# Position pairs of an embedding tile taken 25 apart instead of side by side

**Profiler page.** How to read it: one execution, slowest core, us unless ns; L and a number is a source line. 1 busy time by engine, 2 the same in 40 slices (tenths; PEclk the granted TensorE clock), 3 DMA queues, 4 the chain that set the end, 5 groups by cost and what they waited for, 6 DMA issues and landing times. The chain is left out here.

```text
span 1753.6 us, 29344 instructions
## 1 busy us (share of the span) xinstructions
PE 1464.1 (83%) x9713; PEld 762.1 (43%) x9713; DVE 975.0 (56%) x2925; ACT 822.1 (47%) x1347; POOL 318.9 (18%) x322
## 2 busy tenths in 40 slices
PE   3435443879997979996899887999899899999998
PEld 1211111853334934442465554666466533333332
DVE  3231111148885178885677764999455555555554
ACT  1132222137673147775788873666433333333332
POOL 7777750000000000002000003333255100000000
PEclk9655555989998989997899996999899879999999
DMA  4899998210000200002000000111000000000000
GB/s 69 44 56 64 54 47 29 67 51 1 1 2 15 85 5 2 1 1 76 1 2 2 2 2 21 49 48 48 28 0 0 0 7 19 19 25 19 19 19 31
DMA packets 61345, 45.21 MB, mean 26 GB/s; under 512 B 10042, under 2 KB 54211, under 8 KB 61112
## 3 DMA queue, kind: packets, MB, share of 16 engines
q1 hardware_dynamic: 54840, 37.25, 15.1%
q0 software_dynamic: 6400, 6.57, 5.9%
HBM read 21.96 MB, written 6.81 MB: 16 GB/s over the span
## 5 line engine op out<-in xcount | busy, mean ns | idle before, releaser
L493 POOL DMA_INDIRECT e_rows<-in_item_emb_dram,e_ids x200 | 188.9, 944 | 63.2 <-issue 60.0
L812 ACT ACTIVATE f_g<-f_pf,gelu_b 128x400 f32<-128x400 f32 x256 | 139.1, 601 | 17.2 <-PE f_pf L756 15.2
L1657 DVE TENSOR_SCALAR x_hm<-x_pf,x_b 128x512 f32<-128x512 f32 x100 | 75.1, 751 | 120.5 <-PE x_pf L1560 120.5
L674 PE MATMUL c_po<-region,toep 100*100 (+3 forms) x1024 | 120.5, 279 | 24.9 <-PEq L449 14.1
L1616 ACT ACTIVATE x_hm<-x_pf,x_b 128x512 f32<-128x512 f32 x100 | 68.7, 687 | 132.8 <-PE x_pf L1560 132.8
L674 PEld LDWEIGHTS c_po<-region,toep 100*100 100x100 f32 (+1 forms) x1024 | 116.9, 175 | 28.5 <-issue 28.3
L756 PE MATMUL f_pf<-f_z,d1c 64*64 64x400 f32 x1024 | 117.7, 532 | 0.0
L1560 PE MATMUL x_pf<-x_xn,x_w1c 64*128 64x512 f32 x400 | 114.8, 651 | 0.0
L858 DVE BATCH_NORM_STATS2 f_stats<-conv_out 100x6 f32<-100x64 f32 x512 | 108.6, 220 | 0.0
L1567 PE MATMUL x_po<-x_hm,x_w 128*64 128x512 f32 x400 | 107.6, 620 | 0.0
L970 POOL TENSOR_TENSOR a_wbase<-a_wbase,ident 128x128 f32<-128x128 f32 x2 | 1.2, 622 | 570.7 <-DMA a_wbase<-in_r_base_dram 570.7
(11 more groups left out here) (257 smaller groups left out, 3119.0 us busy)
## 6 DMA issues: line engine op xcount, KB each, us to landing
toep<-lag_kernels SPq DMA_DIRECT2D x32, 314.1 KB
region<-e_x SPq DMA_DIRECT2D x100, 64.0 KB
out_dram<-x_outs SPq DMA_DIRECT2D x25, 256.0 KB, 2.0
r_wa<-expert_w SPq DMA_DIRECT2D x64, 64.5 KB, 1.8
r_wb<-expert_w SPq DMA_DIRECT2D x64, 64.5 KB, 1.8
e_rows<-in_item_emb_dram,e_ids POOLq DMA_INDIRECT x200
expert_w<-in_r_w_dram SPq DMA_DIRECT2D x1, 2193.0 KB, 8.1
e_dft<-in_dft_dram SPq DMA_DIRECT2D x1, 315.6 KB
```

The costliest lines, as they stand in the source:

```text
L493: pool.indirect_dma_start(rows[:, t % SLOTS, q * HID:(q + 1) * HID], None, D["item_emb"], bass.IndirectOffsetOnAxis(ap=ids[:, token:token ...
L674: mm = pe.matmul(po[k][bank][0:NJ, (2 * po_par + ch) * NB:(2 * po_par + ch + 1) * NB], toep[0:rows, k, 2 * bank + ch, a:a + SEQ - 1:2], G. ...
L812: act.activation(g[:, n % 2, 2 * ck + par, :], pf[2 * ck + par][:, 0:COLS], ACT.Gelu, bias=G.gelu_b[:, layer, ck:ck + 1]).then_inc(gelu_do ...
L1657: dve.tensor_scalar(hm[:, 1, ck, :], pf[1][:, :], b1[:, ck:ck + 1], 0.0, ALU.add, ALU.max).then_inc(relu1, 1)
```

**Starting point.**

| what | value |
|---|---|
| median of three runs | 1748.63 us (1746.66 to 1750.01) |
| the profiled execution: its own time, its span | 1755.39 us, 1753.6 us |
| mean granted TensorE clock | 0.888 of full speed |
| busy over the span: TensorE, VectorE, ScalarE, GpSimd | 83%, 56%, 47%, 18% |
| hardware queue q1, whole span | 54840 packets, 37.25 MB, 15.1% of 16 engines' span |
| `region` writes (line 474) | 100 of 64.0 KB, issued from 36.1 to 296.1 us |
| gathers (line 493) | 200, issued from 3.0 to 251.6 us, 0.944 us each, 0.30 us between them |
| ScalarE's waits at line 563 for `region` writes | 80.5 us, 13 times |

**Task.**

```python
x = item_emb[input_ids] + pos_emb[None, :, :]      # ids (128, 200), rows of 64 floats
x = _ln(x, ln0_w, ln0_b)
for l in range(2):
    f = jnp.fft.rfft(x, axis=1, norm='ortho')
    y = jnp.fft.irfft(f * w, n=seq_len, axis=1, norm='ortho')
    x = _ln(y + x, fln_w[l], fln_b[l])
    ...
```

**Change tried.** The tile `t` now takes the pairs `t`, `25 + t`, `50 + t` and `75 + t` instead of `4t` to `4t + 3`: in the gathers' token numbers, in the position embeddings that are added (four columns 25 apart), and in the partition that each write goes to. The sizes, the counts and the order of instructions and the waits are the same. `NT` is 25, `PAIR_TILE` is 4, `TILE_TOKENS` is 8.

```diff
                 def step(t, k):
                     sp.wait_ge(x0_ready, t + 1)
                     for q in range(PAIR_TILE):
-                        pair = t * PAIR_TILE + q
+                        pair = q * NT + t
                         sp.dma_start(G.bp[pair:pair + 1, :, :], x0[:, k, q * NB:(q + 1) * NB]).then_inc(stored[k], 16)
...
                     for q in range(TILE_TOKENS):
-                        token = t * TILE_TOKENS + q
+                        token = 2 * (q // 2 * NT + t) + q % 2
                         pool.indirect_dma_start(
...
                         dve.tensor_tensor(z[:].rearrange("p (j b) -> p j b", b=NB),
                                           pz[:, :].rearrange("p (j b) -> p j b", b=NB),
-                                          pos[:, ds(t * PAIR_TILE, PAIR_TILE)].unsqueeze(2).to_broadcast([128, PAIR_TILE, NB]),
+                                          pos[:, :].rearrange("p (q t) -> p q t", t=NT)[:, :, t].unsqueeze(2).to_broadcast([128, PAIR_TILE, NB]),
                                           ALU.add).then_inc(z_ready, 1)
```

**After the run.** Run time went down by 1.5%.

The kernel after takes 1723.07 us (median of four runs, 1720.10 to 1727.74) against 1749.32 us before (four runs, 1746.66 to 1750.82). The ratio is 0.9854, with a 95% interval of 0.9826 to 0.9882: 26 us or 1.5% faster, forecast 24. The two profiled executions differ by more, 1753.6 to 1718.2 us of span. Of the 8.3, 7.3 go with the granted TensorE clock, which differed between the two executions in three stretches that start and end with the same matmuls: from 1055.4 us on, 194.1 us at 0.92 of full speed before and 191.1 at 0.94 after; from 1412.4 us on, 332.1 at 0.99 and 329.2 at 1.00; and the last 9.1 us at 0.89 and 7.7 at 0.96. The medians, 26 us apart, do not ask for those 8 us.

A forecast was written before the change was run, and what follows sets the result against it. The prediction took the embedding stage to be bound by gather issue and full DMA engines at nearly the same pace. Of at most 30 us it took 24: 1748.6 - 24 = 1725 us, range 1713 to 1750.

The forecast's parts named there:

- The DMA engines are full, and the writes are why: Embedding stage: hardware queue 57.8% and gathers 44.1% fill the engines; 512-byte writes into one partition are slow, 167 ns each.
- The gathers stand behind the writes: End of embedding stage: the last gather is issued by 252.6 us, but its rows are turned only at 272.5.
- ScalarE's waits for a buffer are part of the backlog: End of embedding stage: ScalarE waits for writes before filling `x0`, and the last `x0` starts at 293.5 us.
- The stage ends near 303 us, and could end at 273: Embedding stage: predicted end near 303 us before the change, and 273 at the earliest after it.
- SyncE's 6.0 us wait at the end of its program: End of embedding stage: a closing wait of 6.0 us after the last write issue at 296.1, giving 303.
- the landing of the last rows: End of embedding stage, after the change: some 3 us for the last gather, issued by 252.6 us, to land.
- the tile's own work: End of embedding stage, after the change: about 12.5 us, 3.6 up to the position add and 9 after.
- the writes 10.1 and not 5: End of embedding stage: one tile's writes were predicted to take about 5 us after the change instead of 8.4.
- difference of 30 us: Embedding stage: the most that the change could save, from an end near 303 us to 273.
- A modest relief clears most of the backlog: Embedding stage: just at the balance, so writes overlapping only in part already clear most of the backlog; 24 us taken.
- Slower, because four destinations hold each other up: Embedding-stage writes wait more on each other: at 10%, 1 us more per tile over 25 tiles, 1773 us; slower 0.09.
- No change, because a single partition is the limit and the writes never overlap: Embedding-stage writes: a single partition is the limit and they never overlap, so the time stays the same; chance 0.23.

**Why the prediction was right, and which of its terms were off.**

Main cause: before, the four writes of an embedding tile went to four neighbouring partitions of one group (4t to 4t + 3), which share one way into the memory, and the sixteen DMA engines, full by the shares of their two queues (102% together), were held up there. After, they go to four groups that do not share it. With the destinations of the writes alone changed the kernel took 1727.5 us against 1751.6, and the convolution behind the stage started at 284.1 us, as after the full change (283.6; before 310.7). With a tile's pairs only 4 apart it started at 283.5 (1730.8 us), and with 16 of the 25 tiles on two neighbours and their partners 32 partitions away at 310.0, the time unchanged (1750.2 us, ratio 0.9993). So it is the group of four that counts, and 32 further lies the same way again. The Trainium skill (SBUF - State Buffer, Door 1: The DMA port swizzle) has four neighbours on one port, partitions 32 apart on that port too, and partitions 4 apart on others; these three runs agree with it.

Point by point:

- *The DMA engines are full, and the writes are why.* This held. From 40 to 250 us the two queues took 102% of the engines' time; after the change a hardware-queue packet takes 122 ns instead of 167, and the shares add up to 86%. The prediction named one partition as the bottleneck, and four neighbours in a row; the runs show that what the four share is the group of four.
- *The gathers stand behind the writes.* This held, and was the largest part: the last gather was issued by 252.7 us in both kernels, and its rows were turned at 258.1 instead of 272.5. The gathers' own packets went from 278 to 242 ns although nothing of them changed in number or size. The Trainium skill (DMA: Bandwidth & Descriptors, Back-pressure in remote DMA) says of transfers between cores that stalled writes stall the source engine's other queues too; these packets, all on one core, behave in the same way.
- *ScalarE's waits for a buffer are part of the backlog.* This held in part. With four buffers and the old destinations the waits (80.5 us in 13 fillings) were gone, and the convolution came 12.4 of 27.1 us earlier: the waits are no mere sign of the slow writes, and not the whole either.
- *The stage ends near 303 us, and could end at 273.* This step was mis-sized, by about 8 and 11 us. The convolution started at 310.7 and 283.6. The prediction took SyncE's 6.0 us wait at the end of its program as the last one; a second wait, for the other buffer's writes, follows it, of 7.4 us before (the last write is issued by 296.7, and 296.7 + 6.0 + 7.4 = 310.1) and 6.5 after. Of the floor's terms, the landing of the last rows, which the prediction put at 3 us from no row, was 5.4 (252.7 to 258.1), the tile's own work 15.4 and not 12.5 (258.1 to 273.5, because it takes turns with the tile before), and the writes 10.1 and not 5 (273.5 to 283.6, by the same measure 16.4 before and not 8.4). Both ends were too early by nearly the same, so that their difference of 30 us stood up well: the stage gave 27.1. That the errors cancel is luck, and the 24 us were chosen below the 30 without a sum of their own.
- *A modest relief clears most of the backlog.* This held. The writes got 27% shorter by the packet, not four times faster, and that was enough: after it no filling of `x0` waits for a write, and GpSimd's issue of gathers, eight in 10 us, sets the stage's pace.
- *Rivals.* Slower, because four destinations hold each other up, did not come: packets of both queues got shorter (167 to 122 and 278 to 242 ns). No change, because a single partition is the limit and the writes never overlap, did not either.

What stays open: why the packets still take 122 ns, when other packets of the same queue take about 53 by the profile before. The 128 pieces of a write still go to one partition, and SyncE issues a tile's four writes one after the other; a form that sends the pieces of several destinations side by side was not tried.

**What to carry to other kernels.**

When many DMA engines write single partition rows in succession, look at which partitions a batch hits: here rows 4 apart were as good as 25 apart, while rows 32 apart were no better than neighbours in a group of four. The sign in a profile is DMA engines at their full share with few GB/s and a long mean packet (here 167 ns for some 490 bytes), and gathers that land long after their issue. More buffers in front of such writes bring back only a part, here 9 of 26 us.

**What the runs showed of the hardware that was not expected.**

The packets of a write are recorded well before the write has landed, and the first ones pass much faster than the last. These rows of the DMA view give the GB/s in slices of 1 us, for the kernel before from 272 us on:

```profile
GB/s 30 27 20 6 2 1 0 0 8 64 68 69 28 25 10 44 27 33 26 42 28 32 25 28 27 26 25 27 47 27 26 27 14 2 0 0 0 0 0 0
```

and for the kernel after from 250 us on:

```profile
GB/s 35 68 35 50 68 8 8 0 12 127 67 43 22 0 0 0 0 64 72 64 54 17 0 0 65 70 73 35 19 0 0 0 0 0 0 0 0 0 0 0
```

No gathers are left at the end of either row. Before, the first packets of a burst pass at 64 to 69 GB/s for three slices; from 281 to 283 us the engines are only 23% busy with them. Then the rate falls to 25 to 28 with all sixteen engines busy, and it stays near there while the next tile's writes stand behind (some slices reach 47). After, a tile's 256 KB pass at 65 to 73 for three slices and are through two slices later, so that no settled rate is seen. By these rows a tile by itself looks much the same in both kernels.

The landings tell them apart. Before, the third tile from the end was in `x0` by 280.6 us, and its packets had passed by about 286. But ScalarE could fill that buffer again only at 293.5 us, after a wait for these writes: by the semaphore events in the trace the four had landed at 286.4, 288.9, 291.3 and 293.4 us, 64 KB every 2.3 us, or 28 GB/s, close to the row's settled rate. At that pace four writes need over 9 us of the 10 that GpSimd takes to issue a tile's gathers. After, the last tile but one was in `x0` by 266.6 us, and its writes landed at 271.6, 273.3, 274.6 and 276.6: 1.7 us apart, the last 10.0 us after the filling instead of 12.8. So the rate of the packets hides the limit of a single tile, and the landing shows it.

The time from the last packet to what waits for the landing is not a fixed one. At the end of the stage the last packet passes at 305.6 us before and 279.1 after, and the convolution starts about 5 us later in both (310.7 and 283.6); for the tile above it was about 7 us.
